# Residual tiles of the output projection through a ring of eight places, loaded six tiles ahead

### What is the reference?

```python
xn = _layernorm(x, axis=-1)
x = x + _L1_attn_ref(xn, w_qkv, w_proj, b_proj) + _L1_ffn_ref(xn, w1, b1, w2, b2)

# _L1_attn_ref: 16 heads of 64, causal
out = einsum('bhts,bhsd->bhtd', softmax(mask(q @ k.T * 0.125)), v)
return out.reshape(B, T, C) @ w_proj.T + b_proj
# _L1_ffn_ref: relu, hidden layer and second weights rounded to 8-bit floats
return einsum('bsh,dh->bsd', float_quantize(relu(x @ w1.T + b1)), float_quantize(w2)) + b2
```

### What was edited?

The places of `XO` are numbered 0 to 11, four in each of the regions of Q of slabs 0, 1 and 2, and each has a semaphore for loads and one for stores. Tiles 0 to 7 use places 0 to 3; tiles 8 to 23 use places 0 to 7 in turn; tiles 24 to 27 use 8 to 11 and tiles 28 to 31 use 0 to 3 again. Tiles up to 11 are loaded two tiles ahead as before. Tiles 12 to 15 are loaded together, two entries of the order ahead of slab 1's first projection. Tiles 16 to 23 are loaded six tiles ahead, at the stores of tiles 10 to 17.

```diff
+X_PLACES = [k % 4 if k < 8 else k % 8 if k < 24 else 8 + k % 4 if k < 28 else k % 4 for k in range(32)]
+def x_turn(k):
+    return X_PLACES[:k + 1].count(X_PLACES[k])
 def x_out(c, k):
-    o = 512 * (k % 4) if k < 24 else 4096 * ((k - 20) // 4) + 512 * (k % 4)
+    b = X_PLACES[k]
+    o = 4096 * (b // 4) + 512 * (b % 4)
     return c.XO[:, o:o + 512]
...
     def load_x1(k):
-        if 4 <= k < 24:
-            e.wait_ge(c.sOU[k % 4], 16 * (k // 4))
+        if x_turn(k) > 1:
+            e.wait_ge(c.sOU[X_PLACES[k]], 16 * (x_turn(k) - 1))
         e.dma_start(out=x_out(c, k),
                     in_=c.x1sp[:, 4096 * s + W * d:4096 * s + W * (d + 1)]
-                    ).then_inc(c.sXL[k % 4] if k < 24 else c.sXT, 16)
+                    ).then_inc(c.sXL[X_PLACES[k]], 16)
...
+    second = order.index(("pj", 1, 0)) - 2
...
+        if n == second:
+            e.wait_ge(c.sNM, 16)
+            for i in range(12, 16):
+                load_x1(i)
...
             store(k, n)
-            if 2 <= k < 22:
+            if 2 <= k < 10:
                 load_x1(k + 2)
+            if 10 <= k < 18:
+                load_x1(k + 6)
             if k == 16:
                 e.wait_ge(c.sNM, 24)
             if 16 <= k < 24:
                 load_x1(k + 8)
...
             xo = x_out(c, k)
-            if k < 24:
-                e.wait_ge(c.sXL[k % 4], 16 * (k // 4 + 1))
-            else:
-                e.wait_ge(c.sXT, 16 * 8)
+            e.wait_ge(c.sXL[X_PLACES[k]], 16 * x_turn(k))
```

More of the change, by code:

```diff
@@ L40 @@
     "sVO", "sSC", "sEX", "sMK", "sPV", "sCP", "sLS", "sSM", "sLR", "sNM",
-    "sXL0", "sXL1", "sXL2", "sXL3", "sXT", "sOT", "sXO", "sOU0", "sOU1", "sOU2", "sOU3",
+    "sXO",
 ]
@@ L237, in build_nc @@
         c.sB = [c.sB0, c.sB1]
-        c.sXL = [c.sXL0, c.sXL1, c.sXL2, c.sXL3]
-        c.sOU = [c.sOU0, c.sOU1, c.sOU2, c.sOU3]
+        c.sXL = [es.enter_context(nc.semaphore("sXL%d" % b)) for b in range(12)]
+        c.sOU = [es.enter_context(nc.semaphore("sOU%d" % b)) for b in range(12)]
         c.plan = plan()
@@ L482, in store @@
         e.dma_start(out=c.out[:, 4096 * s + W * d:4096 * s + W * (d + 1)],
-                    in_=x_out(c, k)).then_inc(c.sOU[k % 4] if k < 24 else c.sOT, 16)
+                    in_=x_out(c, k)).then_inc(c.sOU[X_PLACES[k]], 16)
     order = tile_order(c)
@@ L516, in sp_program @@
             k += 1
-    for i in range(4):
-        e.wait_ge(c.sOU[i], 16 * 6)
-    e.wait_ge(c.sOT, 16 * 8)
+    for b in range(12):
+        e.wait_ge(c.sOU[b], 16 * X_PLACES.count(b))
 def pool_program(c, e):
```

### Where does the old version spend its time?

How to read it: one execution, slowest core, us unless ns; L and a number is a source line. 1 busy time by engine, 2 the same in 40 slices (tenths; PEclk the granted TensorE clock), 3 DMA queues, 4 the chain that set the end, 5 groups by cost and what they waited for, 6 DMA issues and landing times.

```text
span 1419.7 us, 22305 instructions; the slowest of 8 cores (1408.5 to 1419.7 us)
## 1 busy us (share of the span) xinstructions
PE 1372.9 (97%) x8096; PEld 565.5 (40%) x8096; DVE 651.5 (46%) x1009; ACT 600.7 (42%) x669; POOL 146.0 (10%) x240
## 2 busy tenths in 40 slices
PE   4998899999999999999999999999999999989999
PEld 1343344444444444444433333333333333323333
DVE  7888522531552696232667225542244411343214
ACT  5675032032023233333256555545555455444451
POOL 0000000000000003540122001220012200112000
PEclk8999999999999999999999999999999999999999
DMA  9413996674742537750577227972178721687412
GB/s 263 157 60 70 244 273 143 176 185 109 226 134 52 171 101 227 252 193 1 105 106 110 54 90 145 154 106 58 53 158 156 107 64 45 149 186 105 76 51 75
DMA packets 64490, 184.09 MB, mean 130 GB/s; under 512 B 7408, under 2 KB 7536, under 8 KB 60800
## 3 DMA queue, kind: packets, MB, share of 16 engines
q0 software_dynamic: 29792, 73.41, 29.6%
q1 hardware_dynamic: 34592, 109.24, 25.0%
HBM read 214.08 MB, written 20.97 MB: 166 GB/s over the span
## 4 chain that ended last, share of the span: by engine, by line
PE 88%; DMA 4%; DVE 3%; issue 2%; ACT 2%; SPq 0%; DVEq 0%; ACTq 0%; POOLq 0%
PE PS L817 18%; PE PS L802 16%; PE PS L674 14%; PE PS L702 13%; PE PS L772 8%; PE PS L853 5%; PE PS L834 5%; PE PS L766 4%; PE PS L862 2%; DMA XO<-x1sp 2%; PE PS L619 1%; DMA AR<-wvo 1%; DMA SC<-fc1s 1%; PE PS L622 1%; DMA X<-x 1%
## 5 line engine op out<-in xcount | busy, mean ns | idle before, releaser
L1079 ACT ACTIVATE PT<-PS,NBP 128x2048 bf16<-128x2048 f32 x96 | 188.8, 1967 | 190.4 <-PE PS L834 190.4
L674 PE MATMUL PS<-H,W1B 128*128 128x512 bf16 x1024 | 234.1, 385 | 18.3 <-ACT H L957 8.1
L802 PE MATMUL PS<-Y,BR 128*128 128x512 fp8e4 x1024 | 234.2, 380 | 0.0
L702 PE MATMUL PS<-Y,W2B 128*128 128x512 bf16 x1024 | 222.8, 379 | 0.7 <-DVE X L1237 0.7
L963 ACT ACTIVATE Y<-PS,CO 128x512 bf16<-128x512 f32 x128 | 87.0, 686 | 273.2 <-PE PS L674 273.2
L674 PEld LDWEIGHTS PS<-H,W1B 128*128 128x128 bf16 x1024 | 99.8, 99 | 144.8 <-issue 32.9
L702 PEld LDWEIGHTS PS<-Y,W2B 128*128 128x128 bf16 x1024 | 99.8, 98 | 121.5 <-issue 1.8
L802 PEld LDWEIGHTS PS<-Y,BR 128*128 128x128 fp8e4 x1024 | 94.2, 98 | 130.5 <-issue 26.9
L1403 DVE TENSOR_SCALAR Y<-PS,CO 128x512 fp8e4<-128x512 f32 x128 | 95.5, 749 | 106.9 <-PE PS L817 106.6
L1085 ACT ACTIVATE PT<-PS,NBP 128x1024 bf16<-128x1024 f32 (+3 forms) x128 | 94.5, 789 | 113.0 <-PE PS L834 112.9
L1237 DVE SCALAR_TENSOR_TENSOR X<-PS,X 128x512 f32<-128x512 f32 x128 | 87.9, 689 | 107.1 <-PE PS L702 107.1
(11 more groups left out here) (115 smaller groups left out, 1221.4 us busy)
## 6 DMA issues: line engine op xcount, KB each, us to landing
WR<-wa POOLq DMA_DIRECT2D x80, 256.0 KB, 4.8
WX<-wa POOLq DMA_DIRECT2D x80, 256.0 KB, 5.0
ZI<-w2l POOLq DMA_DIRECT2D x16, 1024.0 KB, 7.5
BR<-w SPq DMA_DIRECT2D x32, 512.0 KB, 3.4
x1sp<-X SPq DMA_DIRECT2D x4, 2048.0 KB, 6.5
XO<-x1sp SPq DMA_DIRECT2D x32, 256.0 KB, 6.3
out<-XO SPq DMA_DIRECT2D x32, 256.0 KB, 5.6
TI<-fc1q SPq DMA_DIRECT2D x12, 512.0 KB, 8.1
```

The lines of the kernel that those rows point to most:

```text
L674: mm = e.matmul(bank(c, i % 4), c.W1B[:, 1024 * g + 128 * fo:1024 * g + 128 * (fo + 1)], hs(c, s, g, 1), start=(g == 0), stop=(g == NCH - 1))
L702: mm = e.matmul(bank(c, i % 4), c.W2B[:, 1024 * g + 128 * d:1024 * g + 128 * (d + 1)], ys(c, s, g, 1), start=(g == 0), stop=(g == NCH - 1))
L802: mm = e.matmul(pb, c.BR[:, 4096 * (b % 2) + 128 * g:4096 * (b % 2) + 128 * (g + 1)], c.Y1[:, W * g:W * (g + 1)], start=(g == 0), stop=(g ...
L1079: e.activation(out=c.PT[:, 2048 * (t % 2):2048 * (t % 2 + 1)], in_=c.PS[:, 0:2048], func=AF.Exp, scale=0.125, bias=c.NBP[:, p:p + 1]).then ...
```

### How long did it take before?

| What | Before |
|---|---|
| time, median of three runs | 1421.42 us (1417.72 to 1421.64) |
| the profiled execution, time and span of its slowest core | 1421.33 us, 1419.7 us |
| TensorE busy | 1372.9 us (97%) |
| VectorE busy | 651.5 us (46%) |
| ScalarE busy | 600.7 us (42%) |
| loads of residual tiles (XO<-x1sp), 32 of 256 KB | 6.3 us median from issue to landing |
| share of those loads in the chain that ended last | 2% |

### Faster or slower?

About level: a run takes 0.44% less time than it did.

The changed kernel took 1415.65 us in the median against 1420.9 us for the kernel before, 15 runs of each. The ratio is 0.9956 with a 95% interval of 0.9946 to 0.9967. In some executions of the kernels here the cores of a die ran at a lower clock and the time was longer; the ratios leave these out, and without them the medians are 1414.81 us (11 runs) and 1420.9 us (13 runs).

The account below looks back on a forecast made before the run. TensorE was taken as the bound, interrupted by the residual; core 5 falls from 1419.7 to about 1411 us, but core 3 ends near 1413, so about 7 us goes: 1414.5 us from 1421.4, range 1410 to 1419.

Parts of the forecast that it names:

- a round: Slab 2's projections: with four places, store landing, load, add, eviction and next matmul take longer than two tiles when DMA is busy.
- slab 3's loads beside those of slab 2: Slab 2's projections: its loads share the DMA engines with slab 3's loads; no separate size given.
- 5.5 us of TensorE's idle time: Core 5, slab 2's projections: TensorE busy 84.51 of 90 us, so 5.5 us of idle time can go.
- 3.6 us of slow clock: Core 5, same stretch: clock 0.96, so 3.6 us of slow matmuls, most of which goes too.
- 3.1 us of idle time at full clock: Core 3, slab 2's projections: TensorE busy 86.93 of 90 us, so it ends near 1413 us from 1416.2.
- the clock dip follows from the idle time: Core 5, slab 2's stretch: the 0.96 clock results from TensorE's idle time, so most of 3.6 us goes.
- core 3 would be the last to end: Whole kernel: core 3 ends near 1413 us, core 5 at about 1411, so core 3 sets the time.
- The other side: Slab 1: six early loads crowd the queue, TensorE waits 5.5 us, dip stays; about 1425 us; chance of slower 0.04.

### Why was the prediction right, and where its reason was not?

Forecast were 1414.5 us from 1421.4, in a range of 1410 to 1419; measured were 1415.65 us against 1420.9 us, a ratio of 0.9956. That is 5.3 us by these medians, and 6.1 us by the medians of the runs that the ratio keeps, where 7 us were forecast.

**The cause.** Residual tiles for slab 2's projections came too late. They were asked for two tiles ahead, which is some 7.5 us by an estimate from the pace of the undisturbed flow, and on the slowest core the loads in this stretch took 10.8 us by the median, because loads for slab 3 were issued along with them. VectorE, which takes its instructions in the order of the program, stood 5.6 to 16.5 us for them, and TensorE 2.0 to 5.6 us behind VectorE's eviction, by core. Two runs show that both halves are needed for the loss. With slab 3's loads moved behind slab 2's projections, four places and two tiles of lead, the kernel took 0.9939 of the time before (0.9924 to 0.9954), and slab 2's six loads in this stretch landed in 8.0 us at most on any core, where the same six took up to 14.5 us before. With slab 3's loads left where they were and three tiles of lead from eight places, it took 0.9958 (0.9943 to 0.9973), although the loads landed no sooner than before. The change does both at once: six of slab 2's eight tiles are asked for during slab 1's projections, where two were before, and so 10 loads are left in the stretch where there were 14.

**The step that failed.** The prediction described the delay as a round: with four places a load has to wait until the store of its place has landed, and the eight places break that round. The trace before shows each load issued 0.43 us after the start of the store ahead of it, so it waited for nothing, and with eight places but two tiles of lead the kernel took 1.0002 of the time before (0.9988 to 1.0015). The places themselves bring nothing; they are what allows a lead of more than two tiles without a wait for a fresh store. With four places and three tiles ahead that wait did appear, loads starting 2.4 to 5.1 us after the store's start on one core, and even so the kernel took 1417.5 us, two runs, where the kernel before took 1424.4 in the same set. The part of the prediction that named slab 3's loads beside those of slab 2 was right; whether they hold each other up in the DMA engines, as it said, or in SyncE's queue ahead of them is not shown.

The Trainium skill says in "Perfetto Trace Analysis", section "Optimization Strategy", that the same gap coming again and again on the engine that should be busy can mean that there is not enough SBUF or PSUM for the next tile. Here it did not mean that: twice the buffers at the same lead left TensorE waiting behind the residual for 2.2 to 6.3 us by core. In "DMA: Bandwidth & Descriptors", section "Issuing engines are not separate DMA queues", it says that DMAs interleave on the same 16 engines whoever starts them. No run here moves a load to another issuing engine, so that is not tested; for loads issued by one engine the delay is shown by the 14.5 us that became 8.0.

**The terms of the sum.** For core 5 the prediction took off 5.5 us of TensorE's idle time and 3.6 us of slow clock, 9.1 us together. From the first eviction of slab 0 to the last of slab 3 this core took 556.6 us before and 548.6 us after, 8.0 us less. In slab 2 both terms went whole: no idle time, and a clock of 1.00. About 0.8 us came back in slab 0, whose tiles are loaded two ahead as before: TensorE waited 1.0 us there behind the residual before and 1.8 us after. For core 3 the prediction took off 3.1 us of idle time at full clock; its stretch went from 551.4 to 549.4 us, 2.0 us less, and in slab 0 its TensorE waited 2.1 us after instead of 1.1. So the terms held, and what the tiles left at two tiles of lead cost differs by a microsecond between the two profiles. That the clock dip follows from the idle time, as the prediction took it, is not shown: it went with the waits, but in the kernel with eight places and two tiles of lead six of eight cores kept 1.00 beside such waits of up to 6.3 us in total.

That core 3 would be the last to end was wrong: in the profiled execution core 0 ended last, at 1418.4 us, since it began its first projection at 866.2 us where the others began at 853.5 to 858.5 us. Its time from there on was 547.9 us, within 0.1 us of the shortest. So that the forecast came within about 1 us of the median is in part luck. It went by the spans of two cores in one execution, and where the cores stand when the projections begin differs by up to 12.7 us, more than the whole gain.

**The other side.** It was feared that the loads issued earlier would crowd slab 1's stretch. From 1000 to 1110 us TensorE was busy 109.08 of 110 us on core 5 both before and after, while the stretch moved 137 GB/s instead of 124. The earlier loads found room.

### What carries over to other kernels?

When an engine waits for a load, compare two times in the stretch where it waits: from the load's issue to its landing, and from its issue to the use in the undisturbed flow. If the issue itself waits for nothing, more buffers help only as far as the issue is then moved earlier. Look also at what is issued beside the late load and is not needed soon: moving that behind the stretch took TensorE's wait away here as well (0.9939 of the time before), with three lines and no new buffer.

### What did the runs show of the hardware that was not expected?

The granted clock does not follow the idle time in a simple way. Over the 65 us around slab 2's projections (1205 to 1270 us), the kernel before shows 0.95 to 0.97 on five cores and 1.00 on three, where 1.00 is the upper of the two levels. With eight places and two tiles of lead, where TensorE is idle about as long, only two cores show a dip, 0.95 and 0.97; core 0 of that kernel is busy for 57.95 of 65 us and keeps 1.00. In the four kernels where TensorE waits at most 2.1 us behind the residual the clock is 1.00 on all cores in this stretch. The longest single wait behind the residual sorts these cores better than the sum, but not cleanly: 2.0 to 4.4 us on the seven cores with a dip, 1.4 to 3.2 us on the nine without. Why one core dips and another does not stays open. A dip costs about what it says: core 5 of the kernel before lost 8.8 us against the 547.8 us that most cores of the changed kernel take from the first eviction to the last, close to its 5.5 us of idle time in slab 2 and 0.05 x 65 = 3.25 us of clock. Core 0 with eight places and two tiles of lead, without a dip, lost 7.1 us, its 7.05 us of idle time.

In the kernel before, a load of 256 KB that took 5.9 us by the median in slab 1 took 10.8 us in slab 2 on the same core, with two loads in each step instead of one. The delay is not there from the first pair: the six loads for slab 2 landed, in order, in 5.6, 10.6, 11.7, 10.1, 11.8 and 11.0 us on that core, and in 5.2, 6.3, 11.5, 13.3, 12.0 and 6.1 us on core 0. Longer landing did not go with less data moved: the stretch of slab 2 carried 153 GB/s, against 124 in the stretch of slab 1.
